# Column factors of the attention weights applied on VectorE after the transposes, with the sums on GpSimd

## The edit

- The column factors are no longer multiplied into the tile ahead of its transposes. The transposes (`turn`) read the second exponentials. The inverse column sums (128 x 64) are transposed by TensorE once a tile (`flip`, a new fill of `ps_t`), and ScalarE copies the result twice, to partitions 0 to 63 and 64 to 127 of `c_t`. VectorE takes the two halves of the tile out of PSUM and multiplies them by `c_t` on the way (`scale`). ScalarE's `turn_copy` and GpSimd's `columns` are gone.
- The column sums over g are made in two steps: GpSimd adds halves and then quarters (`tree`), and VectorE reduces what is left, 256 elements in place of 1024.
- Nine groups of row sums, not ten, are made by VectorE, and seven, not six, by the far exponentials' accumulator.
- On TensorE flip, end, prepare and ask stand ahead of the weighting; on ScalarE their copies stand between the first four and the last four far exponentials. Joining and ending move by one slot, the preparations to slots of their own, and the pipeline is one slot longer.

```diff
-    DVE_SUMS = 10
+    DVE_SUMS = 9
...
-        col_sum, col_inv = sb("a_col_sum", [P, 2, L]), sb("a_col_inv", [P, 2, L])
+        half_sum, part_sum = sb("a_half_sum", [P, T // 2]), sb("a_part_sum", [P, 2, T // 4])
+        col_sum, col_inv, c_t = sb("a_col_sum", [P, 2, L]), sb("a_col_inv", [P, 2, L]), sb("a_c_t", [P, 2, P])
...
-            b, at = n // PER_B + 1, n % PER_B - 30
-            return b if b < B and 0 <= at < 5 else None, at
+            slots = (28, 29, 32, 33, 36)
+            b, at = n // PER_B + 1, n % PER_B
+            return (b, slots.index(at)) if b < B and at in slots else (None, None)
...
-            return (n - 14) // UNIT if n % UNIT == 2 and 14 <= n and (n - 14) // UNIT < UNITS else None
+            return (n - 15) // UNIT if n % UNIT == 3 and 15 <= n and (n - 15) // UNIT < UNITS else None
...
+                if 0 <= n - 5 < N:
+                    add("flip", n - 5)
+                if ends(n) is not None:
+                    add("end", ends(n))
...
+        by_act, by_dve = [w for w in fill if w[0] != "turn"], [w for w in fill if w[0] == "turn"]
+        nth = {w: i + 1 for part in (by_act, by_dve) for i, w in enumerate(part)}
+        kinds = list(fill)
...
-                if i >= 2:
-                    pe.wait_ge(emptied, i - 1)
+                if i >= 2 and kinds[i - 2][0] == "turn":
+                    pe.wait_ge(scaled2, nth[kinds[i - 2]])
+                elif i >= 2:
+                    pe.wait_ge(emptied, nth[kinds[i - 2]])
                 return ps_t[:, i % 2, :]
...
             def weigh(u, j):
                 b, part, h = unit(u)
                 if j == 0:
-                    pe.wait_ge(emptied, fill["turn", UNIT * u + UNIT - 1, 1] + 1)
+                    pe.wait_ge(scaled2, nth["turn", UNIT * u + UNIT - 1, 1])
...
+            def flip(t):
+                out = place(fill["flip", t])
+                pe.wait_ge(col_inverted, t + 1)
+                transpose(nc, out[0:L, 0:P], col_inv[:, t % 2, :], k["ident"][:]).then_inc(filled, 1)
+
             def turn(t):
-                pe.wait_ge(scaled2, t + 1)
+                pe.wait_ge(exp2, t + 1)
...
             for n in range(END + 1):
                 if n < N:
                     score(n)
+                if 0 <= n - 5 < N:
+                    flip(n - 5)
+                if ends(n) is not None:
+                    end(ends(n))
                 b, at = prepared(n)
                 if b is not None:
                     prepare(b, at)
                 if asked(n) is not None:
                     ask(asked(n))
-                if 10 <= n and (n - 10) // UNIT < UNITS:
-                    weigh((n - 10) // UNIT, (n - 10) % UNIT)
+                if 11 <= n and (n - 11) // UNIT < UNITS:
+                    weigh((n - 11) // UNIT, (n - 11) % UNIT)
                 if joins(n) is not None:
                     join(joins(n))
-                if ends(n) is not None:
-                    end(ends(n))
                 if 0 <= n - 6 < N:
                     turn(n - 6)
...
-            def turn_copy(t):
-                u, j = t // UNIT, t % UNIT
-                for half in range(2):
-                    i = fill["turn", t, half]
-                    act.wait_ge(filled, i + 1)
-                    if j == 0 and half == 0 and u >= 2:
-                        act.wait_ge(weighted, u - 1)
-                    nc.scalar.activation(a_t[:, u % 2, 4 * half:4 * half + 4, j * P:(j + 1) * P], ps_t[:, i % 2, :].rearrange("p (i q) -> p i q", q=P),
-                                         ACT.Copy).then_inc(emptied, 1)
+            def flip_copy(t):
+                i = fill["flip", t]
+                act.wait_ge(filled, i + 1)
+                if t >= 2:
+                    act.wait_ge(scaled2, 2 * (t - 1))
+                nc.scalar.activation(c_t[0:L, t % 2, :], ps_t[0:L, i % 2, 0:P], ACT.Copy)
+                nc.scalar.activation(c_t[L:P, t % 2, :], ps_t[0:L, i % 2, 0:P], ACT.Copy).then_inc(emptied, 1)
...
-            def far(t):
+            def far(t, groups):
                 act.wait_ge(maxed, t + 1)
                 if t >= 2:
                     act.wait_ge(row_inverted, t - 1)
                 if t >= RING:
                     act.wait_ge(filled, fill["turn", t - RING, 1] + 1)
-                for g in range(NEAR, F):
+                for g in groups:
                     total = {} if g < DVE_SUMS else {"accum_out": row_sum[:, t % 2, g:g + 1]}
                     last = nc.scalar.activation(s[:, t % RING, g * L:(g + 1) * L], ps_s[:, t % 2, g * L:(g + 1) * L], ACT.Exp,
                                                 bias=minus_top[:, t % 2, g:g + 1], **total)
-                last.then_inc(exp_far, 1)
+                if groups[-1] == F - 1:
+                    last.then_inc(exp_far, 1)
...
-                if 0 <= n - 7 < N:
-                    turn_copy(n - 7)
                 if joins(n) is not None:
                     u_copy(joins(n))
                 if 0 <= n - 3 < N:
                     second(n - 3)
                 if 0 <= n - 1 < N:
-                    far(n - 1)
+                    far(n - 1, range(NEAR, NEAR + 4))
+                if 0 <= n - 5 < N:
+                    flip_copy(n - 5)
+                if ends(n) is not None:
+                    end_copy(ends(n))
                 b, at = prepared(n)
                 if b is not None:
                     prepare_copy(b, at)
                 if asked(n) is not None:
                     ask_copy(asked(n))
-                if ends(n) is not None:
-                    end_copy(ends(n))
+                if 0 <= n - 1 < N:
+                    far(n - 1, range(NEAR + 4, F))
                 if 0 <= n - 1 < N:
                     near(n - 1)
...
-            def columns(t):
-                pool.wait_ge(col_inverted, t + 1)
-                view = s[:, t % RING].rearrange("p (g m) -> p g m", g=F)
-                pool.tensor_tensor(view, view, col_inv[:, t % 2, None, :].to_broadcast([P, F, L]), ALU.mult).then_inc(scaled2, 1)
+            def tree(t):
+                pool.wait_ge(exp2, t + 1)
+                if t >= 1:
+                    pool.wait_ge(quartered, t)
+                pool.tensor_tensor(half_sum[:], s[:, t % RING, 0:T // 2], s[:, t % RING, T // 2:T], ALU.add).then_inc(halved, 1)
+                pool.wait_ge(halved, t + 1)
+                if t >= 2:
+                    pool.wait_ge(col_summed, t - 1)
+                pool.tensor_tensor(part_sum[:, t % 2], half_sum[:, 0:T // 4], half_sum[:, T // 4:T // 2], ALU.add).then_inc(quartered, 1)
...
+                if 0 <= n - 4 < N:
+                    tree(n - 4)
                 if 0 <= n - 2 < N:
                     rows(n - 2)
-                if 0 <= n - 5 < N:
-                    columns(n - 5)
...
             def column_sums(t):
-                dve.wait_ge(exp2, t + 1)
-                nc.vector.tensor_reduce(col_sum[:, t % 2], s[:, t % RING].rearrange("p (g m) -> p m g", g=F), AX.X, ALU.add).then_inc(col_summed, 1)
+                dve.wait_ge(quartered, t + 1)
+                nc.vector.tensor_reduce(col_sum[:, t % 2], part_sum[:, t % 2].rearrange("p (g m) -> p m g", m=L), AX.X, ALU.add).then_inc(col_summed, 1)
 
             def column_inverse(t):
                 dve.wait_ge(col_summed, t + 1)
                 if t >= 2:
-                    dve.wait_ge(scaled2, t - 1)
-                nc.vector.reciprocal(col_inv[:, t % 2], col_sum[:, t % 2]).then_inc(col_inverted, 1)
+                    dve.wait_ge(filled, fill["flip", t - 2] + 1)
+                nc.vector.reciprocal(col_inv[:, t % 2, :], col_sum[:, t % 2]).then_inc(col_inverted, 1)
+
+            def scale(t, half):
+                u, j = t // UNIT, t % UNIT
+                i = fill["turn", t, half]
+                dve.wait_ge(filled, i + 1)
+                if half == 0:
+                    dve.wait_ge(emptied, nth["flip", t])
+                if j == 0 and half == 0 and u >= 2:
+                    dve.wait_ge(weighted, u - 1)
+                nc.vector.tensor_tensor(a_t[:, u % 2, 4 * half:4 * half + 4, j * P:(j + 1) * P], ps_t[:, i % 2, :].rearrange("p (i q) -> p i q", q=P),
+                                        c_t[:, t % 2, None, :].to_broadcast([P, 4, P]), ALU.mult).then_inc(scaled2, 1)
...
             for n in range(END + 1):
                 if 0 <= n - 1 < N:
                     top(n - 1)
+                if 0 <= n - 7 < N:
+                    scale(n - 7, 0)
+                if 0 <= n - 7 < N:
+                    scale(n - 7, 1)
                 if 0 <= n - 2 < N:
                     row_sums(n - 2)
-                if 0 <= n - 5 < N:
-                    column_inverse(n - 5)
                 if 0 <= n - 2 < N:
                     row_inverse(n - 2)
+                if 0 <= n - 4 < N:
+                    column_sums(n - 4)
                 if 0 <= n - 1 < N:
                     shift(n - 1)
                 if 0 <= n - 4 < N:
-                    column_sums(n - 4)
```

(30 more changed lines are left out.)

## What the kernel has to compute

```python
B, L, F, C, H, FF = (8, 64, 16, 128, 8, 512)
def _L0_conv_ref(x, wq, bq, wk, bk, wv, bv, wo, bo, ln1_g, ln1_b, w1, b1, w2, b2, ln2_g, ln2_b):
    ...
    scores = jnp.einsum('bhlfc,bhmgc->bhlfmg', q, k) / jnp.sqrt(jnp.float32(c))
    a = jax.nn.softmax(scores, axis=4)
    a = jax.nn.softmax(a, axis=5)
    z = jnp.einsum('bhlfmg,bhmgc->bhlfc', a, v)
    z = jnp.transpose(z, (0, 2, 3, 4, 1)).reshape(b_, l, f, c * h)
    attn_out = z @ wo.T + bo
    ...
```

## Baseline

| | before |
|---|---|
| measured, median of 3 | 3801.84 us |
| the profiled execution: its time | 3796.32 us |
| the profiled execution: its span | 3794.6 us |
| TensorE (PE) busy | 3600.3 us, 95% |
| ScalarE (ACT) busy | 3298.3 us, 87% |
| VectorE (DVE) busy | 3175.2 us, 84% |
| GpSimd (POOL) busy | 2890.7 us, 76% |

### Profiler output for the unedited kernel

One profiled execution on the slowest core, in us unless ns is written; L12 is line 12 of the kernel. 1 busy time (PEld: TensorE's weight loads), 2 busy tenths in 40 slices (PEclk: granted clock), 3 DMA queues, 4 the chain that ended last, 5 costly groups with the idle time before them and its releaser, 6 DMA issues. The chain is left out here.

```text
span 3794.6 us, 57257 instructions
## 1 busy us (share of the span) xinstructions
PE 3600.3 (95%) x14908; PEld 2094.6 (55%) x14908; DVE 3175.2 (84%) x4915; ACT 3298.3 (87%) x11330; POOL 2890.7 (76%) x2154
## 2 busy tenths in 40 slices
PE   7999999999999999999999999998887999999877
PEld 4555555555555555555555555554445777777556
DVE  5999999999999999999999999996556777776531
ACT  6999999999999999999999999997656777777521
POOL 4888888888888888888888888886553888888600
PEclk8999999999999999999999999999987999999868
DMA  1000000000000000000001000000001111112326
GB/s 46 1 1 1 12 1 1 12 1 1 1 12 1 1 12 1 1 12 1 1 1 29 1 1 1 1 1 1 1 1 45 57 58 57 58 57 59 109 73 245
DMA packets 73675, 92.27 MB, mean 24 GB/s; under 512 B 9867, under 2 KB 37586, under 8 KB 73362
## 3 DMA queue, kind: packets, MB, share of 16 engines
q1 hardware_dynamic: 72050, 87.40, 7.6%
q10 hardware_dynamic: 1312, 1.31, 0.1%
HBM read 79.78 MB, written 4.72 MB: 22 GB/s over the span
## 5 line engine op out<-in xcount | busy, mean ns | idle before, releaser
L409 ACT ACTIVATE a_s<-a_ps_s,a_minus_top 128x64 f32<-128x64 f32 x4096 | 1284.0, 648 | 5.3 <-DVE a_minus_top L495 5.3
L461 POOL TENSOR_TENSOR a_s<-a_s,a_row_inv 128x1024 f32<-128x1024 f32 x512 | 974.0, 1902 | 396.1 <-DVE a_row_inv L530 394.9
L466 POOL TENSOR_TENSOR a_s<-a_s,a_col_inv 128x1024 f32<-128x1024 f32 x512 | 1211.7, 2367 | 0.0
L409 ACT ACTIVATION_READ_ACCUMULATOR a_s<-a_ps_s,a_minus_top 128x1 f32 x3072 | 1026.1, 550 | 0.0
L295 PE MATMUL a_ps_s<-a_x_k,a_q_t 128*128 128x512 f32 x2048 | 993.1, 608 | 33.8 <-ACT a_s L409 8.1
L512 DVE TENSOR_REDUCE a_col_sum<-a_s 128x64 f32<-128x1024 f32 x512 | 994.5, 1942 | 0.0
L306 PE MATMUL a_ps_u<-a_a_t,x_tok 128*128 128x512 f32 x2048 | 964.1, 593 | 2.8 <-ACT a_u_t L386 2.8
L379 ACT ACTIVATE a_a_t<-a_ps_t 128x512 f32<-128x512 f32 x1024 | 719.2, 909 | 21.2 <-PE a_ps_t L36 21.1
L421 ACT ACTIVATE a_s<-a_s 128x1024 f32<-128x1024 f32 x512 | 698.8, 1365 | 0.4 <-POOL a_s L461 0.4
L306 PEld LDWEIGHTS a_ps_u<-a_a_t,x_tok 128*128 128x128 f32 x2048 | 387.3, 190 | 480.5 <-issue 476.5
L36 PEld LDWEIGHTS a_ps_t<-ident,a_s 128*128 128x128 f32 x4096 | 475.6, 141 | 319.8 <-issue 261.2
(11 more groups left out here) (240 smaller groups left out, 4570.2 us busy)
## 6 DMA issues: line engine op xcount, KB each, us to landing
m_reach<-sums SPq DMA_DIRECT2D x128, 256.0 KB, 3.1
ring_w<-in_L_ffn_weight SPq DMA_DIRECT2D x128, 256.0 KB, 7.9
x_in<-in_x SPq DMA_DIRECT2D x8, 512.0 KB, 4.6
x_tok<-in_x SPq DMA_DIRECT2D x16, 256.0 KB, 5.8
m_c_t<-m_bc_t SPq DMA_DIRECT2D x32, 128.0 KB, 2.3
out<-e_out SPq DMA_DIRECT2D x16, 256.0 KB, 2.3
y<-e_y_quad ACTq DMA_DIRECT2D x64, 4.0 KB
s_w_qkv<-in_L_conv_wk ACTq DMA_DIRECT2D x1, 512.0 KB, 5.0
```

The costliest lines, as they stand in the source:

```text
L409: last = nc.scalar.activation(s[:, t % RING, g * L:(g + 1) * L], ps_s[:, t % 2, g * L:(g + 1) * L], ACT.Exp, bias=minus_top[:, t % 2, g:g ...
L461: pool.tensor_tensor(view, view, row_inv[:, t % 2, :, None].to_broadcast([P, F, L]), ALU.mult).then_inc(scaled1, 1)
L466: pool.tensor_tensor(view, view, col_inv[:, t % 2, None, :].to_broadcast([P, F, L]), ALU.mult).then_inc(scaled2, 1)
```

## Expected

TensorE was to bound the attention at 4.96 us a tile against 5.05: 0.09 us over 512 tiles, 46 us, less about 5 us for the extra slot and a little for fitting, giving 3760 us, range 3718 to 3812 us.

## Measured

Change in run time: -1.7%.

The kernel after the change takes 3739.24 us, the median of four runs (3732.99 to 3741.21), against 3801.12 us for the kernel before (3799.92 to 3804.68): a ratio of 0.9833, with a 95% interval of 0.9816 to 0.985. That is 62 us, or 1.7%, faster.

A forecast was written before the change was run, and what follows sets the result against it.

The forecast's parts named there:

- ScalarE closed the loop before: Attention before the change: TensorE's next score waits for ScalarE's far exponentials, ScalarE busy 498.38 of 500 us, 5.05 us a tile.
- two copies a tile leave ScalarE for two small ones: ScalarE in attention: loses about 1.0 us, gains 0.5 for small copies and 0.1 for an accumulator; 4.6 to 4.7 us a tile.
- VectorE at some 4.7 us a tile: VectorE in attention: 1.94 us reduction becomes 0.5, two scalings of some 0.6 us come in, row sum shrinks; some 4.7 us.
- GpSimd's two additions at 1.9 us: GpSimd in attention: 2.37 us of work a tile swapped for two additions, estimated at 1.9 us together.
- TensorE is left as the bound: Attention after the change: TensorE's own work sets the pace, 4.96 us a tile against 5.05, 46 us over 512 tiles.
- the term for TensorE's tile: TensorE in attention: 4.33 us without waits, 0.43 asking and joining, about 0.07 preparations and ends, about 0.13 flip: 4.96 us.
- the longer pipeline and the fitting: End of attention: extra slot gives back about 5 us; imperfect fitting of four engines over nine tenths full, a little more.
- The strongest way to the other side: VectorE's scaling holds up TensorE's flips and transposes; 0.1 us more a tile, about 3850 us; slower by over 0.2%: chance 0.17.

## Review

### Why the prediction was right, and where its sizes were off

The main cause of the outcome: the change takes work off ScalarE, which set the pace of the attention before, and pays for it on VectorE and GpSimd by shrinking the column sums, until TensorE's own instruction stream is the limit. A tile takes 4.92 us in place of 5.04, which over 512 tiles is the whole gain of 62 us (3801.12 to 3739.24 us).

- **The prediction said that ScalarE closed the loop before.** It did. Half of the second exponential left out of the kernel before, an edit that relieves ScalarE alone, brought it to 3714.69 us, 87 us less; three quarters of VectorE's column sum left out brought 3798.58 us against 3801.99 us, within the uncertainty, though VectorE fell from 97% to 71% busy. "Perfetto Trace Analysis" of the Trainium skill, section "Identifying the Most-Contended Engine", says that the most contended engine is the one with the highest occupancy, but that TensorE's matmul occupancy is no good measure of how near it is to its limit. Here the occupancies were 99.7% for ScalarE, 98.1% for TensorE and 96.6% for VectorE, and the runs agree with both: ScalarE, the fullest, was the bound, and TensorE's share misled. At 98.1% its tile still fell from 5.04 to 4.92 us with a transpose of 0.11 us added, over 4%, since waits for ScalarE hid in drawn-out instructions (1.15 us from transposes to the next score and not 0.87, and a score that gave way after 1.82 us and not 1.72).
- **The prediction said that two copies a tile leave ScalarE for two small ones.** They do: two of 913 ns against 276 and 268 ns. The 913 ns are a record drawn out while ScalarE was the bound (the same copy is recorded with 617 ns where half of the second exponential is left out), and the forecast rightly counted the pair by pace, about 1.0 us: in the kernel before the first of a pair starts at 1002.87 and the next instruction at 1003.83 us. ScalarE was forecast to need 4.6 to 4.7 us a tile, and its busy 95.5% of 4.926 us (203 tiles in 1000 us) is 4.70 us.
- **The prediction put VectorE at some 4.7 us a tile and GpSimd's two additions at 1.9 us, under TensorE's need.** The reduction over 256 elements took 510 ns (0.5 us forecast), a scaling 680 ns with overlap (some 0.6 us), the two additions 2006 ns (1.9 us). VectorE is busy for 96.3% of 4.926 us, 4.74 us, against 4.7 us forecast. With the old reduction of 1943 ns in place of the 510 VectorE would need some 6.2 us a tile, an estimate from these numbers that no run tests.
- **The prediction said that TensorE is left as the bound.** It is. In 479 of 494 slots of the new kernel TensorE goes from transposes to the next score in 0.87 us and from score to the next work in 1.72 us, its distances without a wait. The transpose of the inverse sums made twice cost 42 us (46.3 us from the first score to the last transpose of the attention), and the distances between scores grew by the 0.11 us of one such transpose wherever TensorE had not waited. Half of the second exponential and half of VectorE's column sum left out of the new kernel brought 3722.80 us; from the first score to the last that is 10.7 us less, of which 8.3 us stand in the slots with a q' product, which waits for a bank that VectorE still reads, and 2.3 us, without a cause shown, in the first 16 tiles. That is all that this relief was worth inside the attention.
- **Mis-sized: the term for TensorE's tile.** It was put at 4.96 us, made of 4.33 for scoring, weighing and transposes, 0.43 for asking and joining, 0.13 for the new transpose and 0.07 for preparations. Measured were 4.31, 0.43, 0.11 and 0.01 of waiting for a bank, and the 0.06 that is left to 4.92 us is what preparations and ends add to four slots in a row without them (19.45 us, 4.86 a tile). The 4.33 came from a slot whose score was itself still slightly drawn out (1.75 us and not 1.72). The 0.04 us are 20 us over 512 tiles. The other way, the forecast set them against 5.05 us a tile where 5.043 were measured before, 4 us. So the gain in the tiles was 62 us and not 46, 16 of the 21 us by which 3739 lies under the 3760 us forecast.
- **Mis-sized: the longer pipeline and the fitting.** The extra slot was charged with 5 us. From the last score to the last transpose it was 38.3 us before and 39.2 us after, 0.9 us: 4 of the 21 us. Four engines all over nine tenths full were expected to fit badly. That misread GpSimd, which was busy for 85% of a stretch of 500 us before (424.67 us) and 80% after (399.14 us); and apart from the 8.3 us of waits for a bank the other three cost each other next to nothing in the steady part.
- **The strongest way to the other side did not occur.** VectorE's scaling between its maximum and its row sums was feared to hold TensorE back by 0.1 us a tile. It does so by 0.05 us in one slot of four, and by 0.3 us in one slot of each batch.
- **The new places of the copies matter little.** Given to the kernel before alone they brought 4 us (3797.88 us); taken from the kernel after they cost 3 us by the medians, and 7.5 us by the end of the attention (5.8 us counted from the first score). In the kernel before TensorE waited 16.4 us in 15 pieces of up to 1.1 us for ScalarE's copy of output rows; with the places alone changed those waits were gone, and its waits for the far exponentials grew from 1.6 to 17.4 us.

### What to carry to other kernels

When several engines stand at 96 to 99.7%, name the bound by taking a little work from one engine at a time; 26% less of VectorE's busy time was worth nothing, and about 0.4 us a tile less of ScalarE's was worth 87 us. Cost TensorE by the start-to-start distances of a slot in which nothing was late, since its busy share hides waits: 490.45 of 500 us looked nearly full with over 4% to gain, and it reads 499.70 with the small waits for a bank and 500.00 without them. Moving an instruction out of a wait pays only as far as the engine that was waited for is not itself the bound.

### What was not expected of the hardware

The recorded duration of ScalarE's instructions was twice as long where the engine was the bound, with the pitch unchanged. The far exponentials of the kernel before and after, between 1000 and 2000 us:

```profile
L409 ACT ACTIVATE a_s<-a_ps_s,a_minus_top 128x64 f32<-128x64 f32 x1584 | 497.5, 653 | 0.0
L409 ACT ACTIVATION_READ_ACCUMULATOR a_s<-a_ps_s,a_minus_top 128x1 f32 x1188 | 398.4, 555 | 0.0
```

```profile
L424 ACT ACTIVATE a_s<-a_ps_s,a_minus_top 128x64 f32<-128x64 f32 x1621 | 469.6, 325 | 3.3
...
L424 ACT ACTIVATION_READ_ACCUMULATOR a_s<-a_ps_s,a_minus_top 128x1 f32 x1418 | 309.7, 218 | 0.0
```

The same instruction is recorded with 653 ns and with 325 ns, while an exponential with its accumulator follows the last by 0.29 us in both. The kernels before and after and the six with one of these edits fall in two groups. Where ScalarE was busy for 498.38 us of 500 or more it is 653 ns (before, and before with the column sum quartered) and 756 ns (before with the places alone changed, 499.51 us); where ScalarE was busy for 440 to 480 us it is 323 to 342 ns. That a standing backlog draws the record out fits all of them, but no run shows what the record is made of. "ScalarE: Activation LUTs" of the Trainium skill, section "What ACT_TABLE_LOAD costs", gives an activation with a bias read from memory about 280 ns and 0.833 ns an element, which makes an estimate of 333 ns for 64 elements: the kernel after agrees, the saturated engine shows twice that. In these kernels a duration so drawn out marked the bound.

The part behind the attention, the same code in every kernel, took from 1142.7 to 1151.7 us. Some of this is TensorE's granted clock in the routing. Two stretches of it, before and after, that start at the same place, 2.0 us behind the start of TensorE's last products of the scan (3564.72 and 3503.27 us); the granted clock is the third number from the end:

```profile
3566.70:3581.70 15.00, 9.00 (x21) 3.67 (x21) 12.01 (x72) 5.00 (x10) 7.40 (x15) 0.53 0.84 294
3581.70:3596.70 15.00, 11.35 (x30) 3.94 (x28) 10.35 (x57) 8.46 (x14) 5.04 (x9) 0.67 0.73 269
```

```profile
3505.30:3520.30 15.00, 9.04 (x21) 3.68 (x21) 12.04 (x72) 5.00 (x10) 7.45 (x15) 0.50 0.85 297
3520.30:3535.30 15.00, 12.16 (x26) 4.01 (x24) 9.55 (x54) 7.41 (x12) 5.02 (x9) 0.50 0.73 267
```

The granted clock stands at half, 1.2 GHz, for 24 us before (about 3567.7 to 3591.6 us) and for 41 us after (about 3503.9 to 3544.9 us). The fall lies in a pause of 4.4 us in TensorE's work before (from 3565.4 us) and at the start of the same pause after (from 3504.0 us). ScalarE's copies in this part span 42.7 us and 47.7 us, 5.0 of the 6.8 us by which the part behind the attention differs. Why the clock returns at one time or the other stays open. The start varies as well: the first score came between 32.3 and 36.2 us in these eight executions. A difference of a few microseconds between two of these kernels should therefore be read from the first score to the end of the attention and not from the total alone.
